# A graph attention layer: the feed-forward stage joined to attention's last unit, and a new order in attention's step

### Which function is being tuned?

```python
mask = adj.astype(jnp.float32) + jnp.eye(n, dtype=jnp.float32)
q = (h @ Wq.T + bq).reshape(n, N_HEADS, D_K)
k = (h @ Wk.T + bk).reshape(n, N_HEADS, D_K)
v = (h @ Wv.T + bv).reshape(n, N_HEADS, D_K)
scores = jnp.einsum('nhd,mhd->hnm', q, k) / jnp.sqrt(jnp.float32(D_K))
scores = jnp.where(mask[None, :, :] == 0, jnp.float32(-1000000000.0), scores)
attn = jax.nn.softmax(scores, axis=-1)
ctx = jnp.einsum('hnm,mhd->nhd', attn, v).reshape(n, D_MODEL)
attn_out = ctx @ Wo.T + bo
h1 = _layer_norm(h + attn_out, ln1_g, ln1_b)
ff = jax.nn.relu(h1 @ W1.T + b1) @ W2.T + b2
h2 = _layer_norm(h1 + ff, ln2_g, ln2_b)
```

### Which lines change?

Everything of the second block moves into the first one's program. Its SBUF tiles are allocated beside those of attention, and its PSUM tiles are the banks of the scores and of the ring. GpSimd's first loads wait for the second block of x. In attention's step the first fill of part 1 is turned after the scores of part 2, and the reciprocal of the row sums is taken earlier. The loop stops ahead of the last unit, whose turning and copies are interleaved with the first token block's projection and normalization. The last token block's down projection, second normalization and store go by tiles of 128 tokens. Functions that only move are left out below; `back_tensor`, `back_scalar` and `back_vector` hold the second block's functions.

```diff
+                pool.wait_ge(x_in[1], 16)
                 for c in range(2):
                     load_part(c)
...
+            wo_ps = [score_ps[0][:, i * BANK:(i + 1) * BANK] for i in range(2)]
+            c_turn_ps = [score_ps[1][:, i * BANK:(i + 1) * BANK] for i in range(2)]
+            LAST = UNITS - 1
+            up_ps = [bank_of(LAST, WEIGHED_FILL - 2), bank_of(LAST, SUMS_FILL)]
+            down_ps = [bank_of(LAST, WEIGHED_FILL), bank_of(UNITS, SUMS_FILL)]
+            tail_ps = [down_ps[0], down_ps[1], up_ps[0], up_ps[1]]
...
                 front_tensor(pe, score)
-                for v in range(UNITS + 1):
+                for v in range(LAST):
                     score(v + 1, 1, 0)
                     score(v + 1, 1, 1)
                     turn(v, 0, 0, 1, 2, 3)
-                    turn(v, 1, 0)
                     score(v + 1, 2, 0)
                     score(v + 1, 2, 1)
-                    turn(v, 1, 1, 2, 3)
+                    turn(v, 1, 0, 1, 2, 3)
                     turn(v, 2, 0)
                     score(v + 1, 3, 0)
                     score(v + 1, 3, 1)
...
+                turn_ctx, project, turn_h1, back_step = back_tensor(pe)
+                pe.wait_ge(wts_in, 48)
+                turn_ctx(0, 0, True)
+                turn(LAST, 0, 0, 1, 2, 3)
+                project(0)
+                turn(LAST, 1, 0, 1, 2, 3)
+                turn(LAST, 2, 0, 1, 2, 3)
+                turn(LAST, 3, 0, 1, 2, 3)
+                turn_sums(LAST)
+                weigh(LAST)
+                turn_ctx(1, 1, False)
+                project(1)
+                turn_h1(0, 0)
+                turn_sums(UNITS)
+                blockwise(pe, back_step)
...
+                ctx_copy, root, h1_copy, back_step = back_scalar(act)
+                act.wait_ge(rows_in, 16 * (len(row_names) + 1))
+                root(0, 0)
+                ctx_copy(1)
+                h1_copy(0, 0, True)
+                blockwise(act, back_step)
+                for q in range(SUB):
+                    act.wait_ge(tail_step, TAIL_STEPS * q + 4)
+                    nc.scalar.activation(std[1][:, q:q + 1], var_eps[1][:, q:q + 1], ACT.Sqrt).then_inc(tail_root, 1)
...
                     add_sums(v - 1)
+                    invert_sums(v - 1)
                     copy_ctx(v - 1)
                     mask_scores(v + 1, 1, 0)
                     mask_scores(v + 1, 1, 1)
                     copy(v, 0)
-                    invert_sums(v - 1)
                     mask_scores(v + 1, 2, 0)
...
+                add_tiles(LAST - 2)
+                normalize(LAST - 2)
+                add_sums(LAST - 1)
+                invert_sums(LAST - 1)
+                copy_ctx(LAST - 1)
+                ctx_copy(0)
+                copy(LAST, 0)
+                copy(LAST, 1)
...
+                first_half(0)
+                copy(LAST, 2)
+                first_half(1)
+                copy(LAST, 3)
+                first_rest()
+                add_tiles(LAST - 1)
+                normalize(LAST - 1)
+                add_sums(LAST)
+                copy_ctx(LAST)
+                invert_sums(LAST)
+                add_tiles(LAST)
+                normalize(LAST)
+                blockwise(dve, back_step)
+                ln2_last(BLOCKS - 1, 1)
```

`first_half` and `first_rest` are the two parts of the first block's `norm`. The last block's down projection, its normalization (cut to its frame) and its stores are new:

```diff
+                def down_last(b):
+                    pe.wait_ge(up_read, FB * b + FB)
+                    pe.wait_ge(down_read, 2 * b)
+                    for q in range(SUB):
+                        for m in range(FB):
+                            last = nc.tensor.matmul(tail_ps[q][:, 0:D], hidden[:, m, q * P:(q + 1) * P],
+                                                    w2_cols[:, m, :], start=(m == 0), stop=(m == FB - 1))
+                        last.then_inc(tail_down, 1)
...
+                def ln2_last(b, par):
...
+                    for q in range(SUB):
+                        last = nc.vector.tensor_tensor(pre[1][:, q, :], h1[par][:, q, :], rows_of["b2"][:, :], ALU.add)
...
+                    for q in range(SUB):
+                        done = TAIL_STEPS * q
+                        x1, one = pre[1][:, q, :], slice(q, q + 1)
+                        dve.wait_ge(tail_down, q + 1)
+                        nc.vector.tensor_tensor(x1, tail_ps[q][:, 0:D], x1,
+                                                ALU.add).then_inc(tail_step, 1)
...
+                        nc.vector.scalar_tensor_tensor(out=final[par][:, q, :], in0=x1, scalar=std_inv[1][:, one],
+                                                       in1=rows_of["s2"][:, :], op0=ALU.mult,
+                                                       op1=ALU.add).then_inc(tail_ready, 1)
...
+                for q in range(SUB):
+                    sp.wait_ge(tail_ready, q + 1)
+                    sp.dma_start(out[ds((BLOCKS - 1) * BANK + q * P, P), :],
+                                 final[1][:, q, :]).then_inc(out_stored[1], 16)
```

More of the change, by code:

```diff
@@ L81, in build_gnn_layer @@
             b1_cols = sb("b1_cols", [P, FB])
+            ctx_t = sb("ctx_t", [P, KB, BANK])
+            h1 = [sb(f"h1_{i}", [P, SUB, D]) for i in range(2)]
+            h1_t = [sb(f"h1_t{i}", [P, KB, BANK]) for i in range(2)]
+            hidden = sb("hidden", [P, FB, BANK])
+            pre = [sb(f"pre{i}", [P, SUB, D]) for i in range(2)]
+            stats = [sb(f"stats{i}", [P, SUB, 6]) for i in range(2)]
+            mean_var = [sb(f"mean_var{i}", [P, SUB, 2]) for i in range(2)]
+            var_eps = [sb(f"var_eps{i}", [P, SUB]) for i in range(2)]
+            idle = sb("idle", [P, 1])
+            std = [sb(f"std{i}", [P, SUB]) for i in range(2)]
+            std_inv = [sb(f"std_inv{i}", [P, SUB]) for i in range(2)]
+            newton = [sb(f"newton{i}", [P, SUB]) for i in range(2)]
+            final = [sb(f"final{i}", [P, SUB, D]) for i in range(2)]
         sb, bank, sem = allocators(whole)
@@ L516, in wait_for_stores @@
                         eng.wait_ge(v_stored[2 * (c - 2 * HALVES) + r], 16 * BLOCKS // V_RING)
+            c_ctx_turned = sem("ctx_turned")
+            c_ctx_copied = sem("ctx_copied_c")
+            h1_turned = sem("h1_turned")
+            h1_copied = sem("h1_copied")
+            wo_done = sem("wo_done")
+            wo_read = sem("wo_read")
+            h1_ready = sem("h1_ready")
+            up_done = sem("up_done")
+            up_read = sem("up_read")
+            down_done = sem("down_done")
@@ new lines, in build_gnn_layer @@
+            down_read = sem("down_read")
+            ln_step = sem("ln_step")
+            std_ready = sem("std_ready")
+            final_ready = sem("final_ready")
+            tail_down = sem("tail_down")
+            tail_step = sem("tail_step")
+            tail_root = sem("tail_root")
+            tail_ready = sem("tail_ready")
+            TAIL_STEPS = 10
+            out_stored = [sem(f"out_stored{i}") for i in range(2)]
+            wo_ps = [score_ps[0][:, i * BANK:(i + 1) * BANK] for i in range(2)]
@@ new lines, in build_gnn_layer, with ln1_before, ln2_before @@
+            c_turn_ps = [score_ps[1][:, i * BANK:(i + 1) * BANK] for i in range(2)]
[3 more added lines that the diff above has]
+            tail_ps = [down_ps[0], down_ps[1], up_ps[0], up_ps[1]]
+            NORM = 17
+            def ln1_before(b):
+                return NORM * (2 * b - 1)
+            def ln2_before(b, last_block):
+                return NORM * (2 * b + (1 if last_block else 2))
@@ new lines, in blockwise, with back_sync, load, store @@
+            def blockwise(eng, step):
+                for b in range(3):
+                    step(b, b % 2, b == 0, False)
+                for i in range((BLOCKS - 4) // 2):
+                    for j in range(2):
+                        step(2 * i + 3 + j, (3 + j) % 2, False, False)
+                step(BLOCKS - 1, 1, False, True)
+            def back_sync(sp):
+                BLOCK_PAIRS = BLOCKS // 2
+                def load(b, par):
+                    sp.wait_ge(wo_read, 2 * b - 2)
+                    sp.dma_start(ctx_in_sb[par][:, :, :], token_block(ctx_dram, b)).then_inc(ctx_in[par], 16)
+                    sp.dma_start(x_in_sb[par][:, :, :], token_block(x, b)).then_inc(xr_in[par], 16)
+                def store(b, par):
+                    sp.wait_ge(final_ready, b + 1)
+                    sp.dma_start(token_block(out, b), final[par][:, :, :]).then_inc(out_stored[par], 16)
+                for i in range(BLOCK_PAIRS - 1):
+                    for par in range(2):
+                        load(2 * i + 2 + par, par)
+                        store(2 * i + par, par)
+                store(BLOCKS - 2, 0)
+                for q in range(SUB):
+                    sp.wait_ge(tail_ready, q + 1)
+                    sp.dma_start(out[ds((BLOCKS - 1) * BANK + q * P, P), :],
+                                 final[1][:, q, :]).then_inc(out_stored[1], 16)
+                sp.wait_ge(out_stored[0], 16 * BLOCK_PAIRS)
```

(223 more changed lines are left out.)

238 lines of the change are left out of this document (3 added, 235 removed).

### What did one profiled run look like?

How to read it: one execution, slowest core, us unless ns; L and a number is a source line. 1 busy time by engine, 2 the same in 40 slices (tenths; PEclk the granted TensorE clock), 3 DMA queues, 4 the chain that set the end, 5 groups by cost and what they waited for, 6 DMA issues and landing times. The chain is left out here.

```text
span 2280.3 us, 50408 instructions
## 1 busy us (share of the span) xinstructions
PE 2244.7 (98%) x19968; PEld 1766.3 (77%) x19968; DVE 1863.3 (82%) x3776; ACT 1923.8 (84%) x2724; POOL 1009.8 (44%) x592
## 2 busy tenths in 40 slices
PE   8999999999999999999999999999999999899997
PEld 4688888888888888888888888888888888667665
DVE  4788888988888888888888988888898888645544
ACT  4499999999999999999999999999999999822221
POOL 6175555555555555555555555555555551000000
PEclk9999999999999999999999999999999999999999
DMA  9632222222222222276222222222222220301110
GB/s 310 225 116 83 86 83 85 78 83 82 80 86 84 82 82 87 78 181 171 87 87 87 87 87 87 87 84 88 82 80 84 82 82 27 98 21 53 56 38 19
DMA packets 152279, 208.80 MB, mean 92 GB/s; under 512 B 16880, under 2 KB 77296, under 8 KB 151280
## 3 DMA queue, kind: packets, MB, share of 16 engines
q1 hardware_dynamic: 151120, 201.39, 29.7%
q0 software_dynamic: 928, 4.19, 0.5%
HBM read 178.26 MB, written 23.07 MB: 88 GB/s over the span
## 5 line engine op out<-in xcount | busy, mean ns | idle before, releaser
L118 POOL TENSOR_SCALAR mask<-adj_part 128x512 bf16<-128x512 int32 x504 | 967.5, 1925 | 877.9 <-DMA adj_part<-in_adj 679.9
L784 DVE CUSTOM_DVE_ANT_0 exps<-score_ps,mask 128x1024 f32<-128x1024 f32 x1024 | 1220.8, 1220 | 39.9 <-PE score_ps L643 26.9
L757 ACT ACTIVATE exps<-exps,neg_max 128x2048 f32<-128x2048 f32 x512 | 1020.4, 1997 | 3.3 <-DVE neg_max L795 3.3
L679 PEld LDWEIGHTS turn_ps<-ident,exps 128*128 128x128 f32 x8192 | 917.5, 140 | 54.4 <-ACT exps L757 2.3
L679 PE MATMUL turn_ps<-ident,exps 128*128 128x128 f32 x8192 | 956.8, 272 | 2.8 <-ACT turned_sb L745 2.5
L745 ACT ACTIVATE turned_sb<-turn_ps 128x512 f32<-128x512 f32 x1536 | 830.8, 597 | 77.5 <-PE turn_ps L679 65.9
L643 PE MATMUL score_ps<-k_stack,q_stack 128*128 128x512 f32 x2048 | 611.1, 420 | 1.5 <-DVE part_max L784 1.5
L695 PE MATMUL turn_ps<-turned_sb,v_sb 128*32 128x256 f32 x8192 | 468.6, 381 | 0.0
L643 PEld LDWEIGHTS score_ps<-k_stack,q_stack 128*128 128x128 f32 x2048 | 336.7, 189 | 117.0 <-issue 53.4
L695 PEld LDWEIGHTS turn_ps<-turned_sb,v_sb 128*32 128x32 f32 x8192 | 253.1, 110 | 175.3 <-issue 21.1
L807 DVE COPY turned_sb<-turn_ps 128x512 f32<-128x512 f32 x512 | 351.2, 686 | 7.5 <-PE turn_ps L679 7.5
(11 more groups left out here) (57 smaller groups left out, 666.8 us busy)
## 6 DMA issues: line engine op xcount, KB each, us to landing
adj_part<-in_adj SPq DMA_DIRECT2D x496, 256.0 KB, 2.8
q_stack<-q_halves SPq DMA_DIRECT2D x256, 64.0 KB, 2.3
q_halves<-turned_sb SPq DMA_DIRECT2D x16, 512.0 KB, 4.7
k_stack<-k_halves SPq DMA_DIRECT2D x16, 512.0 KB, 8.5
exps<-in_x_T SPq DMA_DIRECT2D x8, 512.0 KB, 11.7
k_stack<-exps SPq DMA_DIRECT2D x32, 128.0 KB, 6.2
k_halves<-turned_sb SPq DMA_DIRECT2D x8, 512.0 KB, 5.3
ctx_rows<-ctx_rows_sb SPq DMA_DIRECT2D x64, 64.0 KB, 2.5
```

The costliest lines, as they stand in the source:

```text
L118: nc.gpsimd.tensor_scalar(mask[buf][:, c * CONV:(c + 1) * CONV], adj_part[c % 2][:, :], 0.0, MASKED, ALU.is_equal, ALU.mult).then_inc(adj_ ...
L679: last = nc.tensor.transpose(bank_of(v, FILLS * k + f)[:, j * P:(j + 1) * P], part[:, kt * P:(kt + 1) * P], ident[:, :])
L757: nc.scalar.activation(exps[s][:, cols], exps[s][:, cols], ACT.Exp, bias=neg_max[:, b, s:s + 1], scale=1.0, accum_out=half_sums[:, b, half ...
L784: nc.vector.tensor_tensor_reduce(out=exps[s][:, part_of(u, k)], in0=score_ps[s][:, :], in1=mask[u // GROUP % 2 * PAIRED + s][:, k * WIDE:( ...
```

### How fast was the old version?

| What | Value |
|---|---|
| Median of three executions | 2282.34 us (2282.15 to 2283.8) |
| The profiled execution: time, span | 2282.16 us, 2280.3 us |
| PE, DVE, ACT, POOL busy over the span | 2244.7, 1863.3, 1923.8, 1009.8 us |
| 70 to 1950 us (attention): PE, ACT, DVE busy | 1878.48, 1789.87, 1658.62 us of 1880 |
| 1985 to 2015 us (the seam): PE busy, granted clock | 21.43 us of 30, 0.89 |
| 2015 to 2270 us (feed-forward): PE busy | 252.54 us of 255 |
| PE's longest wait for x's first two blocks, both together | 5.4 us, 6.8 us |

### Faster or slower?

New time over old: 1.0346, so slower.

The changed kernel takes 2361.03 us, the median of three executions (2359.72 to 2363.71 us), which is used from here on; the fourth, with a granted clock of 0.753 where the others had 0.999 or more, took 2859.47 us and counts only in the median of all four, 2362.37 us. The kernel before takes 2282.24 us: a ratio of 1.0346, interval 1.0325 to 1.0366. The change makes it 3.5% slower, on the side that was forecast, and above the range of 2320 to 2356 us.

A forecast was written before the change was run, and what follows sets the result against it. It took the matrix engine to bound attention, busy 1878 of 1880 us. From 2282.3 us, plus 76 in attention's units, minus 13 at the seam, 5 at the end and 1 for first loads: 2339 us, range 2320 to 2356.

The forecast's parts named there:

- the side that was forecast: Whole kernel: slower by over 0.2%, chance 0.87; faster by over 0.2% had 0.11, within 0.2% had 0.02.
- How the loss arises: Attention's step: part 1's first transposes come after part 2's scores, ScalarE keeps its order, its bank comes free late; 76 us.
- the size of the stand: Attention's step: the matrix engine waits 0.6 us for the late bank in about 126 units, 76 us.
- The slip: Attention's step: ScalarE's last exponential and the copies behind it come 1.0 us later.
- the time to spare: Attention's step before the change: the bank was ready 0.4 us ahead of the transposes that write it.
- That nothing absorbs it: Rest of attention's step: transposes, weighing and scores follow in order on the matrix engine, so the 0.6 us wait stays.
- The reciprocal's new place: Attention's row sums: moving the reciprocal saves VectorE time that isn't the bound; no term in the sum.
- The seam: Last unit's first transpose to first feed-forward matmul: 37.1 us becomes 24 us, 13 us less.
- The end: Last matmul to the end of the span: 10.4 us becomes 5.5 us, 5 us less.
- The start: Kernel's beginning: the first loads may give 1 us.

### Why the prediction had the mechanism right, and where its sum fell short

The main cause of the outcome is the new order in attention's step: the matrix engine turns the first fill of part 1 one group of scores later, ScalarE keeps its order, and each of 126 steps grows by 0.77 us. With the fill's turning put back ahead of the scores, and all other parts of the change kept, the kernel took 2264.41 us in place of 2361.03; with that order alone in the kernel before, it took 2378.98 us, 96.6 us more than without.

- **How the loss arises** was forecast as it came. ScalarE works in program order: copy of part 1's first fill, last exponential, next copies. The fill is turned one group of scores later, so ScalarE idles 0.83 us in each step, its later copies slip by 0.96 us, and the matrix engine stands for a bank of the ring. With half of the scores ahead of the fill ScalarE idled 0.31 us, and the kernel took 2294.25 us. With ScalarE's exponential ahead of that copy, and part 3's scores ahead of part 2's first fill, the scores of part 2 still stood ahead of part 1's turning and the kernel took 2291.17 us. So the order on the matrix engine need not cost what it did: most of the loss is the disagreement of two engines' orders. About 26 us stayed, read as a wait of the scores on VectorE. ScalarE's order wasn't changed by itself.
- **The step that failed is the size of the stand**, the time in which the matrix engine waits for the bank. It was put at 0.6 us a unit and 76 us in all; it is 15.52 - 14.75 = 0.77 us and 97 us. The slip was about right (1.0 us forecast, 0.96 measured); the time to spare was wrong. The prediction let a copy free its bank 0.55 us after its start, a fourth of four copies that overlap at their ends (2.18 us). But a single copy lasts 0.60 us, and the matrix engine's next turning begins 0.13 us after its end (copies from 1009.52, turning at 1010.25): 0.73 us from the copy's start to the use of the bank. It is 0.73 us too with that order alone in the kernel before, and 0.74 us with half of the scores ahead. By that link the kernel before had 0.2 us to spare and not 0.4 (copies from 1968.24, so 1968.97 against a turning at 1969.19). The kernel with half of the scores ahead bears this out: the copies slipped 0.43 us there and a unit grew by 0.26, so 0.17 us were to spare. With 0.4 it would have lost 126 x 0.03 = 4 us, and it took 29.8 us more than with the old order put back. The mis-sized stand, 126 x 0.17 = 21 us, makes up nearly all of the 22 us by which 2361 lies above 2339. The range ended 17 us above 2339.
- **That nothing absorbs it**, since the ring runs through every unit, held: the matrix engine waited on ScalarE's copies 127 times, against 2 before, and 126 steps of 0.77 us make the whole 97.0 us by which attention grew.
- **The reciprocal's new place** was forecast to give nothing, as VectorE isn't the bound. It stands in the kernel of 2264.41 us, which shows no loss by it. What it gives by itself wasn't tried.
- **The seam**, from the end of attention's last full step to the first feed-forward matmul: 13 us forecast, 37.1 - 24.1 = 13.0 us by the marks. The forecast put the matrix engine's work in it at 20.6 us, and it was busy for 21.37 of the 24.1 us, against 25.75 of 37.1 before. Part of the gain is the clock, which the forecast did not name. Before, the matrix engine idled 3.63 us at the seam, and from 1996 to 2002 its granted clock was 0.50, the lower of its two levels (1.2 GHz); the first projection's 16 matmuls took 6.22 us. With the stages joined the granted clock was 1.00 (2.4 GHz) all through, and they took 3.62 us. **The end**, from the last matmul's end: 5 us forecast, 10.4 - 5.3 = 5.1 us. Together with 0.2 us at the start they make 18.3 us, and the kernel with the old order put back stands 18.0 us under the kernel before's 2282.41 us. The split is read from the traces; the three weren't run apart.
- **The start** was put at 1 us and gave 0.2 us. The first scores began 1.8 us earlier (65.66 against 67.46), after a wait of 0.47 us for the first queries' loads. By the third group of scores all but 0.2 us of that was lost (79.41 against 79.61), with waits of 0.91 us for those loads and 0.48 us for VectorE on the way.

```profile
65.66 0.70 PE L988 MATMUL score_ps<-k_stack,q_stack 128*128 128x512 f32 x2 [0.47 <-DMA q_stack<-q_halves]
67.27 0.73 PE L988 MATMUL score_ps<-k_stack,q_stack 128*128 128x512 f32 x2 [0.91 <-DMA q_stack<-q_halves]
...
76.27 3.70 PE L386 MATMUL turn_ps<-exps,w_cols 128*128 128x512 f32 x8 [0.48 <-DVE turned_sb L471]
79.41 1.50 PE L988 MATMUL score_ps<-k_stack,q_stack 128*128 128x512 f32 x4
```

### What carries over to other kernels?

When two engines pass buffers to each other in every step, their two programs have to be read as one order. Moving a line on one engine means walking around the ring, from the moved piece through the other engine's queue to the next buffer that the first engine needs, and comparing that walk with the time to spare. The delay that reaches the first engine is the slip less that spare: 0.96 less 0.2 us here. Count each link from start to start (from a copy's start to the start of the work that it lets go), from a row where that wait does end last: 0.73 us here, where a fourth of four overlapped copies is 0.55. A few tenths of a microsecond, times the number of steps, outweigh a whole stage joined to another: here 97 us against 18.

### What was not expected of the hardware, and how the trace shows it?

A stand of the matrix engine can leave its busy time as it was. These are the windows from 70 to 1950 us (columns: length, then busy us and instructions of PE, PEld, DVE, ACT and POOL, granted clock, DMA share, GB/s) of the changed kernel with the first fill's turning put back ahead of the scores (2264.41 us):

```profile
70.00:1950.00 1880.00, 1878.48 (x18372) 1516.97 (x18371) 1668.26 (x3200) 1789.65 (x2516) 970.68 (x560) 1.00 0.32 92
```

and of the changed kernel with ScalarE's exponential and part 3's scores moved to follow the new order (2291.17 us):

```profile
70.00:1950.00 1880.00, 1878.00 (x18103) 1486.18 (x18102) 1639.84 (x3156) 1763.73 (x2479) 969.40 (x559) 1.00 0.33 92
```

PE is busy for 1878 us in both, yet the second does 18103 matmuls in place of 18372, 1.5% fewer, and its units last 14.96 us in place of 14.75. The weight loads' busy time falls by 2.0%, from 1516.97 to 1486.18 us, so instructions and PEld tell it and PE doesn't. The Trainium skill, in "Perfetto Trace Analysis", section "Identifying the Most-Contended Engine", calls the matmuls' busy share a poor measure of a kernel's distance from its peak and names the weight loads' busy share, among others, in its place. These two windows agree with it.

The same holds for waits. With half of the scores ahead of the fill (2294.25 us) the scores of part 3 start at 1007.82, are drawn 1.17 us long and followed by turning at 1009.11: 0.27 us later than the 1.02 us after which turning starts where no bank is late, while the row of turning carries no bracket of idle time. The Trainium skill, in the same page's section "Tensor Engine Instruction (MATMUL, LD_WEIGHTS)", says that a matmul's end is computed from its size and a delay of SBUF and is not observed. The rows agree in so far as, in the kernel before, a group of scores drawn 1.18 us long from 1965.44 is followed by turning at 1966.46, after 1.02 us.
